# Node degrees summed by the casting engine, and token routing unrolled over four uneven groups of graphs

## The diff under test

The adjacency cast becomes one instruction per tile of 128 rows, and each also accumulates its row sums into `deg`; the matmuls with the column of ones go, and VectorE no longer copies the degrees. In the routing, four groups of 2, 4, 5 and 5 graphs take the place of the quarters, the loops over graphs are unrolled in Python, ScalarE normalises straight into the rows that are scattered (with scale and shift that GpSimd prepares), TensorE turns those, and the statistics write their final place without a copy. GpSimd's order of powers and scatters is another one too.

```diff
 def cast(b):
...
-                nc.scalar.activation(adj_bf[:], adj_in, ACT.Copy).then_inc(adj_cast, 1)
+                for it in range(T):
+                    m = nc.scalar.activation(adj_bf[:, it, :], adj_in[:, it, :], ACT.Copy,
+                                             accum_out=deg[:, bass.ds(b * T + it, 1)])
+                m.then_inc(adj_cast, 1)
...
-            def degrees(b):
-                pe.wait_ge(adjT_ready, b * 2 + 2)
-                pe.wait_ge(kd_ready, b + 1)
-                for it in range(T):
-                    for jt in range(T):
-                        m = nc.tensor.matmul(deg_ps[:, it:it + 1], adjT[:, b, jt, it * P:(it + 1) * P],
-                                             ones_h[:], start=(jt == 0), stop=(jt == T - 1))
-                m.then_inc(deg_pe, 1)
...
-                    if h == 3 and more:
-                        degrees(b + 1)
...
 def begin_sum(b):
-                dve.wait_ge(deg_pe, b + 1)
-                nc.vector.tensor_copy(deg[:, bass.ds(b * T, T)], deg_ps)
-                nc.vector.tensor_scalar(lone[:, b % 2, :], deg_ps, 0.0, None, ALU.is_equal)
+                dve.wait_ge(adj_cast, b + 1)
+                nc.vector.tensor_scalar(lone[:, b % 2, :], deg[:, bass.ds(b * T, T)], 0.0, None, ALU.is_equal)
...
+    GROUPS = [range(0, 2), range(2, 6), range(6, 11), range(11, 16)]
...
 # GpSimd
+            def deviations(g):
+                n = tiles(g)
+                pool.wait_ge(stats_ready, g + 1)
+                for k in range(n.start, n.stop, 16):
+                    part = slice(k, min(k + 16, n.stop))
+                    nc.gpsimd.tensor_tensor(rstd[:, part], mv[:, part, 1], neg_half[:, 0:part.stop - k], ALU.pow)
+                chain.link(nc.gpsimd.tensor_tensor(neg_mean[:, n], mv[:, n, 0], neg_one[:, n], ALU.mult))
+                nc.gpsimd.tensor_tensor(shift[:, n], neg_mean[:, n], rstd[:, n], ALU.mult).then_inc(rstd_ready, 1)
...
             deviations(0)
             deviations(1)
-            deviations(2)
             pool.wait_ge(zeroed, E * 16)
             scatter(0)
+            deviations(2)
+            scatter(1)
             deviations(3)
-            scatter(1)
             scatter(2)
             scatter(3)
...
 # ScalarE
+            def normalise(b):
+                for k in range(b * T, (b + 1) * T):
+                    m = nc.scalar.activation(xn[:, k, :], x_all[:, k, :], ACT.Identity, scale=rstd[:, k:k + 1],
+                                             bias=shift[:, k:k + 1])
+                m.then_inc(xn_ready, 1)
...
+            for g, graphs in enumerate(GROUPS):
+                act.wait_ge(rstd_ready, g + 1)
+                for b in graphs:
+                    normalise(b)
+                    if b > graphs.start or g > 1:
+                        move(b - 1)
+                    if g > 1 and b == graphs.start:
+                        exponentials(g - 1)
+                if g == 0 or g == len(GROUPS) - 1:
+                    move(graphs.stop - 1)
+                    exponentials(g)
...
 # TensorE
+            turn(0)
+            for g, graphs in enumerate(GROUPS):
+                for b in graphs:
+                    ahead = b + 1 < B and (g > 0 or b + 1 < graphs.stop)
+                    if ahead:
+                        turn(b + 1)
+                    logits(b)
+                    if b + 1 < B and not ahead:
+                        turn(b + 1)
+                places(g)
...
 # VectorE
             statistics(0)
             statistics(1)
-            normalise(0)
-            statistics(2)
             dve.wait_ge(w_in, 32)
             dve.wait_ge(consts_ready, 1)
             route(0)
-            normalise(1)
+            statistics(2)
+            route(1)
             statistics(3)
-            route(1)
-            normalise(2)
             route(2)
-            normalise(3)
             route(3)
```

More of the change, by code:

```diff
@@ L75, in build @@
         ones = sb("ones", [P, P])
-        ones_h = sb("ones_h", [P, 1], F16)
         neg_half = sb("neg_half", [P, 16])
@@ L94, in build @@
             with ExitStack() as stage:
-                gat_layer(nc, t, stage, x_all, adjT, deg, ident, ident_bf, ones, ones_h, neg_half, psum,
+                gat_layer(nc, t, stage, x_all, adjT, deg, ident, ident_bf, ones, neg_half, psum,
                           const_ready, q_spread, room)
@@ L104, in build, with gat_layer @@
             attention_layer(nc, t, stage, x_all, out, ident, ident_bf, ones, neg_half, psum, aw)
-def gat_layer(nc, t, stage, x_all, adjT, deg, ident, ident_bf, ones, ones_h, neg_half, banks, const_ready, q_spread, room):
+def gat_layer(nc, t, stage, x_all, adjT, deg, ident, ident_bf, ones, neg_half, banks, const_ready, q_spread, room):
     psum = banks.banks
@@ L185, in gat_layer @@
     kmax_pe = sem("kmax_pe")
-    deg_pe = sem("deg_pe")
     kd_ready = sem("kd_ready")
@@ L209, in gat_layer @@
     k_tok = bank_s[:, 0:T * H].rearrange("p (t h) -> p t h", t=T)
-    deg_ps = bank_s[:, 64:64 + T]
     kmax_ps = bank_s[:, 128:128 + H]
@@ L265, in _ @@
             nc.gpsimd.memset(ones[:], 1.0).then_inc(const_ready, 1)
-            nc.gpsimd.memset(ones_h[:], 1.0).then_inc(const_ready, 1)
             chain.link(nc.gpsimd.memset(ident[:], 0.0))
@@ L471, in attend @@
                 m.then_inc(head_pe, 1)
-            pe.wait_ge(const_ready, 3)
+            pe.wait_ge(const_ready, 2)
             turn_adj(0)
@@ L493, in _ @@
             spread_max(0)
-            degrees(0)
             pe.wait_ge(value_w_ready, 2)
@@ L621, in _ @@
             dve.wait_ge(w_in, 8 * 16)
-            dve.wait_ge(const_ready, 3)
+            dve.wait_ge(const_ready, 2)
             nc.vector.tensor_tensor(qk_sum[:, 0:1], qk_w[:, 0:1], qk_w[:, 1:2], ALU.add)
@@ L666, in route_tokens @@
     stats = sb("r_stats", [P, T, 6])
-    mv_slot = sb("r_mv_slot", [P, T, 2])
     mv = sb("r_mv", [P, NT, 2])
@@ L671, in route_tokens @@
     xn = sb("r_xn", [P, NT, D])
-    xn_slot = sb("r_xn_slot", [P, 2, T, D])
+    neg_one = sb("r_neg_one", [P, NT])
+    neg_mean = sb("r_neg_mean", [P, NT])
+    shift = sb("r_shift", [P, NT])
     xnT = sb("r_xnT", [P, 2, N])
@@ L700, in route_tokens @@
     xn_ready = sem("r_xn_ready")
-    xn_copied = sem("r_xn_copied")
     xnT_pe = sem("r_xnT_pe")
@@ L714, in route_tokens, with tiles @@
     scattered = sem("scattered")
[L716 to L723, removed]
+    GROUPS = [range(0, 2), range(2, 6), range(6, 11), range(11, 16)]
+    def tiles(g):
+        return slice(GROUPS[g].start * T, GROUPS[g].stop * T)
     with nc.Block() as block:
@@ L740, in _ @@
             nc.gpsimd.memset(zero[:], 0.0).then_inc(zero_ready, 1)
+            nc.gpsimd.memset(neg_one[:], -1.0)
             chain = Chain(pool, chain_p)
@@ L750, in _, with scatter @@
             nc.gpsimd.tensor_copy(spare[:], spare_i[:]).then_inc(consts_ready, 1)
[L752 to L759, removed]
+            def deviations(g):
[6 more added lines that the diff above has]
+                nc.gpsimd.tensor_tensor(shift[:, n], neg_mean[:, n], rstd[:, n], ALU.mult).then_inc(rstd_ready, 1)
+            def scatter(g):
+                pool.wait_ge(dest_ready, g + 1)
+                n = tiles(g)
+                for k in range(n.start, n.stop):
                     nc.gpsimd.indirect_dma_start(out=expert_in[:, :],
-                                                 out_offset=bass.IndirectOffsetOnAxis(ap=dest_u[:, n:n + 1], axis=0),
-                                                 in_=xn[:, n, :], in_offset=None).then_inc(scattered, 16)
+                                                 out_offset=bass.IndirectOffsetOnAxis(ap=dest_u[:, k:k + 1], axis=0),
+                                                 in_=xn[:, k, :], in_offset=None).then_inc(scattered, 16)
             deviations(0)
             deviations(1)
-            deviations(2)
             pool.wait_ge(zeroed, E * 16)
             scatter(0)
+            deviations(2)
+            scatter(1)
             deviations(3)
-            scatter(1)
             scatter(2)
@@ new lines, in move, with exponentials @@
+            def move(b):
+                act.wait_ge(xnT_pe, b + 1)
+                nc.scalar.activation(xnT[:, b % 2, :], psum.banks[b % 2], ACT.Copy).then_inc(xnT_ready, 1)
+            def exponentials(g):
+                act.wait_ge(top_ready, g + 1)
+                nc.scalar.activation(prob[:, tiles(g)], prob[:, tiles(g)], ACT.Exp).then_inc(prob_ready, 1)
+            for g, graphs in enumerate(GROUPS):
[9 more added lines that the diff above has]
+                    exponentials(g)
@@ L788, in _ @@
+            act.wait_ge(prob_ready, len(GROUPS))
         @block.tensor
         def _(pe):
-            pe.wait_ge(w_in, 32)
[L791 to L812, removed]
@@ new lines, in turn, with logits @@
+            def turn(b):
+                pe.wait_ge(xn_ready, b + 1)
+                if b > 1:
+                    pe.wait_ge(xnT_ready, b - 1)
```

(36 more changed lines are left out.)

## What the kernel has to compute

```python
# layer 1: graph attention; a row of adj without neighbours gets uniform attention
masked = leaky_relu(q + k.T + (1 - adj) * -1e9); out = softmax(masked) @ feat_proj ...
# layer 2: mixture of experts on T = 8192 tokens, top 1 of E = 8, capacity C
xn     = layernorm(x)
logits = xn @ gate_w + gate_b;  idx = argmax(softmax(logits))
pos    = (cumsum(one_hot(idx)) * one_hot(idx)).sum(-1) - 1;  kept = pos < C
buf[idx, pos] = xn        # rows scattered to their expert; dropped where not kept
# layer 3: graph convolution
d = sum(adj + eye, axis=-1) ** -0.5
```

## Baseline

| | before |
|---|---|
| median of 3 runs | 2466.11 us |
| the profiled execution's own time | 2459.68 us |
| span of its profile | 2458.0 us |
| busy: TensorE matmul, weight load | 2126.1 us (86%), 1360.2 us (55%) |
| busy: VectorE, ScalarE, GpSimd | 1618.5 us (66%), 1186.7 us (48%), 552.1 us (22%) |
| mean granted TensorE clock | 0.903 |
| end of the first layer in the span | about 729 us |
| first and last indirect DMA of the routing issued | 768.6 us and 851.8 us |
| first load of the experts | 859.7 us |

### Profiler output for the unedited kernel

One profiled execution on the slowest core, in us unless ns is written; L12 is line 12 of the kernel. 1 busy time (PEld: TensorE's weight loads), 2 busy tenths in 40 slices (PEclk: granted clock), 3 DMA queues, 4 the chain that ended last, 5 costly groups with the idle time before them and its releaser, 6 DMA issues.

```text
span 2458.0 us, 45846 instructions
## 1 busy us (share of the span) xinstructions
PE 2126.1 (86%) x14067; PEld 1360.2 (55%) x14131; DVE 1618.5 (66%) x3979; ACT 1186.7 (48%) x2652; POOL 552.1 (22%) x543
## 2 busy tenths in 40 slices
PE   7999999999974289746589999999999999999983
PEld 5888888888874267523334444444444444444441
DVE  4877787777877300177467777777776777767752
ACT  4656665666632044344245554545554555544541
POOL 0000000000005620276101322322322322322323
PEclk9999999999995589877799999999999999999986
DMA  3222122221211142111111101111101111101100
GB/s 118 91 77 82 64 96 71 77 85 61 79 54 66 46 132 91 45 34 25 33 34 33 31 14 38 37 35 38 33 14 36 38 34 38 38 7 38 38 1 9
DMA packets 86128, 123.49 MB, mean 50 GB/s; under 512 B 22997, under 2 KB 47705, under 8 KB 85977
## 3 DMA queue, kind: packets, MB, share of 16 engines
q1 hardware_dynamic: 77656, 107.32, 15.2%
q0 software_dynamic: 5248, 13.64, 1.8%
q10 hardware_dynamic: 3072, 0.53, 0.1%
HBM read 70.32 MB, written 19.14 MB: 36 GB/s over the span
## 4 chain that ended last, share of the span: by engine, by line
PE 37%; issue 5%; DVE 5%; ACT 2%; POOL 2%; ACTq 1%; POOLq 0%; DVEq 0%
PE banks L1972 7%; PE banks L1976 6%; PE banks L1955 5%; PE banks L2012 4%; PE banks L1997 3%; DVE a_top L2130 3%; PE banks L2035 2%; PE banks L2040 2%; PE banks L1958 2%; ACTq L1901 1%; PE banks L2029 1%; PE banks L2014 1%; ACT a_prob L1867 1%; PE banks L2054 1%; PE banks L1994 1%
## 5 line engine op out<-in xcount | busy, mean ns | idle before, releaser
L1867 ACT ACTIVATE a_prob<-banks,exp_scale 128x512 f32<-128x512 f32 x640 | 429.6, 686 | 456.2 <-PE banks L1955 303.2
L2130 DVE TENSOR_REDUCE a_top<-banks 128x1 f32<-128x384 f32 (+3 forms) x704 | 416.3, 636 | 177.7 <-PE banks L2014 172.5
L469 PEld LDWEIGHTS banks<-value,weight 128*128 128x128 f32 x4096 | 478.8, 195 | 39.6 <-issue 39.4
L469 PE MATMUL banks<-value,weight 128*128 (+1 forms) x4096 | 484.9, 278 | 1.7 <-ACT value L336 1.3
L571 DVE SCALAR_TENSOR_TENSOR weight<-q_row,k_steep,adjT 128x512 f32<-128x512 f32 x512 | 350.2, 746 | 15.6 <-issue 10.8
L1955 PE MATMUL banks<-q,k 98*128 98x512 f16 x640 | 247.4, 388 | 28.0 <-ACT a_prob L1867 14.1
L2012 PE MATMUL banks<-k,q 96*128 96x512 f16 (+3 forms) x1024 | 255.9, 307 | 15.1 <-DMA k<-k_lo 5.1
L345 ACT ACTIVATE head_share<-banks,rden 128x128 f32<-128x128 f32 x512 | 146.3, 369 | 202.1 <-DVE rden L582 200.9
L1972 PE MATMUL banks<-a_prob,a_v 128*32 128x512 f32 x1280 | 189.1, 665 | 24.3 <-ACT a_prob L1867 22.4
L1976 PE MATMUL banks<-a_prob,ones 128*32 128x512 f32 x1280 | 179.7, 635 | 0.0
L1835 POOL TENSOR_TENSOR r<-s,neg_half 128x16 f32<-128x16 f32 x32 | 93.0, 2907 | 377.9 <-DVE s L2082 377.9
(11 more groups left out here) (308 smaller groups left out, 3454.6 us busy)
## 6 DMA issues: line engine op xcount, KB each, us to landing
q_row<-q_spread SPq DMA_DIRECT2D x128, 256.0 KB, 3.8
room<-in_adj_dram SPq DMA_DIRECT2D x16, 1024.0 KB, 5.6
q<-q_hi SPq DMA_DIRECT2D x128, 128.0 KB, 2.3
q<-q_lo SPq DMA_DIRECT2D x64, 128.0 KB, 2.3
expert_in<-zero SPq DMA_DIRECT2D x8, 640.0 KB, 6.3
rows<-expert_in SPq DMA_DIRECT2D x8, 640.0 KB, 4.0
expert_out<-y POOLq DMA_DIRECT2D x8, 640.0 KB, 3.2
x_all<-in_x_dram SPq DMA_DIRECT2D x16, 256.0 KB, 2.8
```

The source lines that it names most:

```text
L469: m = nc.tensor.matmul(bank_o[h % 2][:, it // 2, it % 2, :], weight[:, h % 2, jt, it * P:(it + 1) * P], value[:, b % 2, jt, h, :], start=( ...
L1867: nc.scalar.activation(prob[:, prob_slot(par, g), n, :], score_bank(g, n), ACT.Exp, scale=exp_scale[:, 0:1]).then_inc(prob_ready, 1)
L2130: nc.vector.tensor_reduce(top[:, sc, n, experts[0]:experts[-1] + 1], ps[:, 0:width].rearrange("p (e k) -> p e k", e=len(experts)), AX, ALU ...
```

## Expected

TensorE was taken to bound the first layer and the indirect DMAs the routing. 2466 us less 31 us for the degrees plus 14 us for the routing made 2449 us, range 2436 to 2461.

## Measured

Faster: a run takes 1.5% less time than it did.

| | before | after |
|---|---|---|
| median of 4 runs | 2467.03 us (2465.45 to 2470.75) | 2428.59 us (2423.0 to 2438.84) |
| ratio to before | | 0.9847, 95% interval 0.981 to 0.9884 |
| the profiled execution's own time | 2459.68 us | 2431.84 us |
| span of its profile | 2458.0 us | 2430.2 us |
| mean granted TensorE clock | 0.903 | 0.899 |

A forecast was written before the change was run, and what follows sets the result against it.

The forecast's parts named there:

- TensorE bounds the first layer: First layer: TensorE is busy for 347.90 of 350 us, and VectorE and ScalarE wait for it.
- the degrees are worth 31 us: First layer: dropping the degree matmuls saves 2.1 us in 14 loop graphs, about 0.5 us in two outside: 31 us.
- the wait of 0.24 us for the turned adjacency: First layer: the next values wait for the same turned adjacency, so that wait stays; the forecast gave no size.
- the longer cast vanishes: First layer: four cast pieces with sums take perhaps 1.4 us longer, hidden in ScalarE's 137.5 us idle before head scaling.
- The way to the other side: First layer: the longer cast delays TensorE 1.4 us in 15 graphs, giving back 21 us; ends at 2470 us; slower: 0.07.
- the routing gets longer: Routing, bound by indirect DMAs: waits between groups' scatters outweigh the earlier start, making it about 14 us longer.
- two gaps of 17 us less 3 and 18 us: Routing: two 17 us gaps in GpSimd's queue, less the old 3 us power and an 18 us earlier first scatter.

## Looking back

### Why the forecast had the direction right and the gain less than half

The forecast was 2449 us from 2466: 31 us less in the first layer, 14 us more in the routing. Measured were 54.8 us less and 11.3 us more in the profiles, and 2428.59 us against 2467.03 as medians.

The main cause of the outcome is that TensorE no longer runs the 16 one-column matmuls that made each graph's degrees, and that these cost more than their own time: behind ten of thirteen such sets between 100 and 640 us the granted TensorE clock fell from 1.00 to 0.50 (from the 2.4 GHz level to the 1.2 GHz level) while TensorE stayed busy, and the work that came next in its queue (the matmuls called the values, and those of the next head) ran slower. With these matmuls put back into the new kernel, their result unread, the first layer ended at 730.2 us of the span, as before the change (729.1 us), instead of 674.4 us. With the same matmuls, but a moving operand of 128 columns instead of one, the clock stayed at 1.00 and the layer ended at 713.6 us. So of the 55.8 us 16.6 us were the clock's, and 39.2 us the matmuls' own, as the kernel with 128 columns prices them.

- That TensorE bounds the first layer was right: it is busy for 350.00 of 350 us after the change, and putting back TensorE's matmuls alone took the layer's whole gain away.
- That the degrees are worth 31 us was the step that failed, in two ways. The forecast took their own duration, 2.1 us for each of 14 graphs and about 0.5 us for each of the two outside the loop, and put the clock behind them at nothing; it was worth 16.6 us. That could be read before the change: the values right after the matmuls took 3.31 us in one graph, those that followed 1.88 us, and the windows there showed 0.50. Averaged over the layer the clock read 0.97 and hid it. And the matmuls' own term was too small: in the loop they lengthened a graph by 2.54 us even where the clock stayed up, and with 128 columns in their place the whole term measured 39.2 us. Part of that is the wait of 0.24 us for the turned adjacency, which the forecast kept and which went: the matmuls waited for both of ScalarE's copies of it, the values that now come first wait for the first copy only, and the trace shows no idle time before them.
- What the forecast did not ask is why 16 such small matmuls take 2.1 us. In the second graph, whose matmuls stand outside the chip's loop with fixed addresses, the same 16 took 0.55 us, and the clock did not fall; inside the loop the trace has a register instruction of 46 ns for each of them. That these make the difference was not tried.
- That the longer cast vanishes was right: with the sums it takes 3.3 us for a graph instead of 1.93 us, the 1.4 us more that were forecast, and TensorE has no idle time in the loop. The way to the other side, in which that cast delays TensorE, did not happen.
- That the routing gets longer was right in its mechanism, and nearly in size (11.3 us measured; the forecast wrote 14, though its own terms, two gaps of 17 us less 3 and 18 us, add up to 13): the first scatter came 17.7 us earlier (18 forecast), but GpSimd's queue then stood without a scatter for 16.0 and 16.8 us (17 forecast), because the powers of a group wait behind the scatters of the group before last, and ScalarE moves a group's last graph only after it has normalised the next group's first. With the new first layer and the old routing the kernel took 2406.15 us, a ratio of 0.9781 to the kernel before against 0.9847 for the whole change, and the routing lasted 130.6 us again, against 141.9 us.

The Trainium skill, on the page "TensorE: Matmul & The Clock Gate", in Part 1, on the clock gate, says that the clock has two levels and that "the default state is throttled, and activity releases the throttle". The traces here agree on the two levels, 0.50 and 1.00, and show one fall after another with TensorE busy throughout, behind the one-column matmuls.

What stays open: why the clock fell ten times between 60 and 640 us and not after every graph's degrees was not tried, nor was how the matmuls fare inside the loop with fixed addresses. Nor was the attention layer, unchanged, which took 1209.6 us in the profile before the change, 1220.0 us in the one after, and about 1218 us in the three experiments' profiles. Executions of one kernel differ by more than that, so it is not known whether some of it belongs to the change.

### What to carry to other kernels

Price a step on a bound TensorE by what runs slower behind it as well: compare the same instruction right after the step and elsewhere, and read the granted clock in windows of 1 or 2 us there, since the mean of a stage hides such falls. Compare also the same instructions inside and outside a loop that the chip runs: here 16 small matmuls took 2.10 us inside and 0.55 us outside. Where one engine's queue issues the transfers that bound a stage, put the small steps that the next group waits for ahead of the present group's transfers, or the earlier start is given back in gaps (the traces show the gaps; that order alone was not tried). Time the two halves of such a change apart: here the new routing cost 11 us that the first layer's 55 us covered.

### What the hardware showed that was not expected

The granted clock fell from 1.00 to 0.50 with TensorE shown busy all through the fall; what came before it was a wait of 0.24 us and 16 matmuls of one column in 2.1 us. The same wait and the same 16 weight loads with 128 columns took 2.15 us, so 128 times the columns cost 0.05 us, and no fall followed in 550 us of the loop. The near equality holds inside the loop only: in the second graph, outside it, the 16 took 0.55 us with one column and 1.07 us with 128.

Summing while casting cost ScalarE 211 ns for each read of the accumulator, and the cast in four pieces 4 x 641 ns against 1926 ns in one.
